# A transformer stack with an expert layer: routing through tables in device memory in place of one-hot matmuls

**Trace summary.** How to read it: one execution, slowest core, us unless ns; L and a number is a source line. 1 busy time by engine, 2 the same in 40 slices (tenths; PEclk the granted TensorE clock), 3 DMA queues, 4 the chain that set the end, 5 groups by cost and what they waited for, 6 DMA issues and landing times. The chain is left out here.

```text
span 1865.2 us, 26731 instructions
## 1 busy us (share of the span) xinstructions
PE 1514.8 (81%) x8776; PEld 842.6 (45%) x8776; DVE 973.3 (52%) x3623; ACT 756.1 (41%) x1555; POOL 483.4 (26%) x1187
## 2 busy tenths in 40 slices
PE   3887898898888898677668978988898888986776
PEld 1464464345633474233224644733464344642323
DVE  5233566464557537556414255556547483475662
ACT  1231364353444435445422223544434353354443
POOL 1001133231223314333301012233313242143332
PEclk9999899999988998878879988988998899988788
DMA  5004211312012210422010032222220213012220
GB/s 158 1 1 49 25 22 22 41 22 31 2 26 27 32 21 3 55 28 33 7 31 1 9 43 26 28 27 27 26 27 2 34 22 44 7 19 40 34 26 12
DMA packets 56856, 50.84 MB, mean 27 GB/s; under 512 B 6867, under 2 KB 54022, under 8 KB 56710
## 3 DMA queue, kind: packets, MB, share of 16 engines
q1 hardware_dynamic: 53430, 43.54, 18.6%
q10 hardware_dynamic: 3280, 5.52, 0.9%
HBM read 8.40 MB, written 2.10 MB: 6 GB/s over the span
## 5 line engine op out<-in xcount | busy, mean ns | idle before, releaser
L1046 DVE CUSTOM_DVE_ANT_0 ps<-ps,mask 128x512 f32<-128x512 f32 (+3 forms) x1024 | 485.4, 512 | 372.4 <-PE ps L1080 368.8
L834 ACT ACTIVATE prob<-ps 128x384 f32<-128x384 f32 (+1 forms) x768 | 389.1, 527 | 420.1 <-PE ps L1080 415.3
L725 POOL TENSOR_SCALAR_AFFINE_SELECT prob<-prob 128x128 f32<-128x128 f32 (+1 forms) x768 | 270.9, 358 | 836.2 <-ACT prob L834 829.3
L1080 PE MATMUL ps<-krep,qrep 96*128 96x512 bf16 (+3 forms) x1024 | 290.4, 327 | 138.6 <-DMA krep<-kpart 70.0
L1080 PE MATMUL ps<-qrep,krep 99*128 99x512 bf16 (+3 forms) x1024 | 287.1, 324 | 9.6 <-ACT prob L834 7.7
L1080 PEld LDWEIGHTS ps<-krep,qrep 96*128 96x128 bf16 x1024 | 97.7, 102 | 385.9 <-DVE qmax L1046 199.9
L1080 PE MATMUL ps<-dispt,rw_sb 128*128 128x512 f32 x448 | 205.0, 606 | 0.4
L1080 PE MATMUL ps<-prob,vaug 128*9 128x512 f32 (+3 forms) x2048 | 191.4, 474 | 0.0
L1046 DVE DVE_READ_ACCUMULATOR2_ANT qmax<- 128x1 f32 x1024 | 144.9, 142 | 0.0
L1080 PEld LDWEIGHTS ps<-dispt,rw_sb 128*128 128x128 f32 x448 | 85.0, 194 | 100.6 <-issue 96.1
L1080 PEld LDWEIGHTS ps<-qrep,krep 99*128 99x128 bf16 x1024 | 94.3, 104 | 48.0 <-ACT prob L834 28.0
(11 more groups left out here) (170 smaller groups left out, 1841.2 us busy)
## 6 DMA issues: line engine op xcount, KB each, us to landing
qrep<-qpart SPq DMA_DIRECT2D x288, 64.0 KB
krep<-kpart SPq DMA_DIRECT2D x288, 64.0 KB
ew_sb<-L_ffn_eW ACTq DMA_DIRECT2D x1, 2048.0 KB, 13.5
x<-L_attn_x SPq DMA_DIRECT2D x8, 256.0 KB, 3.7
out<-x SPq DMA_DIRECT2D x8, 256.0 KB, 5.0
rw_sb<-L_ffn_rW ACTq DMA_DIRECT2D x1, 1024.0 KB, 5.8
qrep<-mrow SPq DMA_DIRECT2D x64, 12.0 KB
rw_sb<-L_ffn_rW ACTq DMA_DIRECT2D x1, 256.0 KB, 2.8
```

The lines of the kernel that those rows point to most:

```text
L725: pool.affine_select(out=v, in_=v, compare_op=ALU.is_ge, fill=0.0, base=0, pattern=blocks_of + [[1, P]], channel_multiplier=-1).then_inc(c ...
L834: act.activation(prob[:, k % PRING, PROB_AT[b]:PROB_TO[b]], bank(B0 + score_bank(k, b), 0, width(b)), ACT.Exp).then_inc(ex, 1)
L1046: ins = dve.tensor_tensor_reduce(out=v, in0=v, in1=mask[:, T - size:T], scale=1.0, scalar=LOWEST, op0=ALU.add, op1=ALU.max, accum_out=qmax ...
L1080: return pe.matmul(o, left, right, start=start, stop=stop, skip_group_check=True)
```

**Starting point.**

- time, median of 3 runs: 1860.0 us (1859.53 to 1862.14)
- span of the profiled execution: 1865.2 us
- TensorE busy (its matmuls): 1514.8 us, 81%
- VectorE busy: 973.3 us, 52%
- ScalarE busy: 756.1 us, 41%
- GpSimd busy: 483.4 us, 26%, 1187 instructions
- DMA engines, mean share of the largest queue: 18.6%
- load of 256 KB of x, issue to landing, median: 3.7 us

**Computes.**

```python
x = x + 0.5 * experts(layernorm(x))
x = x + latent_attention(layernorm(x))          # 16 heads, causal
x = x + 0.5 * experts(layernorm(x))
x = x + 0.5 * channel_mix(layernorm(x))
x = x + chunk_attention(layernorm(x))           # 16 heads
x = x + 0.5 * channel_mix(layernorm(x))

def experts(x):                                  # E = 8, k = 2, per batch row T = 512
    capacity = int(T / E * 1.25)                 # 80
    h = relu(relu(x @ rW1 + rb1) @ rW2 + rb2)    # router, hidden size 512
    scales, e = top_k(softmax(h @ rW3 + rb3), k)
    pos = how many earlier choices of this batch row took the same expert
    slots[e, pos] = x where pos < capacity       # 8 x 80 = 640 slots of 128 channels
    out = relu(slots @ eW1 + eb1) @ eW2 + eb2    # per expert
    return sum over the k choices of scale * out[e, pos], 0 where pos >= capacity
```

**Change tried.** The one-hot matrices go. VectorE works out for each token and each of its two choices the number of its slot, and writes it into a table. GpSimd sends the tokens to a buffer in device memory with indirect DMAs (8 for each (m, s), each of 128 rows of 512 bytes); one plain DMA loads the buffer slot by slot, and five transposes bring it into the layout of the experts' input. The experts' outputs are stored by a plain DMA, and 8 more indirect DMAs fetch for each token the rows of its choices, which VectorE multiplies with the gates and adds to x in 8 operations of 128x128. The plan gets `send`, `load`, `keep` and `fetch` steps with `NEXT` between them. Not shown: the table arithmetic's buffers, the clearing of the device buffers at the start, waits that guard reused buffers, and the removal of `weight` (the multiplication by the gates) and of the copies of the turned matrices.

```diff
+        sent = [nc.dram_tensor(f"sent{s}", [SLOTS_B, C], F32) for s in range(PAIR)]
+        made = [nc.dram_tensor(f"made{s}", [SLOTS_B, C], F32) for s in range(PAIR)]
...
         def dispatch(m, s):
-            return ([("matrix", m, s, 0), ("matrix", m, s, 1), NEXT, ("matrix", m, s, 2), ("matrix", m, s, 3), ("disp", m, s),
-                     ("weight", m, s, 0), ("weight", m, s, 1), ("weight", m, s, 2), NEXT, ("weight", m, s, 3), NEXT])
-
-        def turned(m, s):
-            return [("dt", m, s, c) for c in range(SC)]
+            steps = [step for part in range(NT) for step in (("send", m, s, part), NEXT)]
+            return steps + [NEXT] * 2 + [("load", m, s)] + [NEXT] * 2 + [("disp", m, s), NEXT]
...
-            return steps + [NEXT] + [("eo", m, j) for j in range(3)] + [NEXT]
+            return steps + [NEXT] + [("eo", m, j) for j in range(3)] + [NEXT, ("keep", m), NEXT, NEXT]
 
         def combine(m, s):
             return [("comb", m, s), NEXT]
...
+        def fetches(m, s):
+            return [step for part in range(NT) for step in (("fetch", m, s, part), NEXT)]
...
-                    + interleave(dispatch(0, 0) + turned(0, 0), dispatch(0, 1)) + interleave(turned(0, 1), experts_norm(1, 0))
-                    + experts(0) + combine(0, 0) + interleave(prepare(0), router(1, 0)[:NC + 2])
-                    + to_logits(1, 0)[NC + 2:] + combine(0, 1) + from_logits(1, 0) + [("rep", 0, 1)])
+                    + interleave(dispatch(0, 0), dispatch(0, 1)) + experts_norm(1, 0)
+                    + experts(0) + fetches(0, 0) + fetches(0, 1) + router(1, 0)[:2 * NC + 1] + combine(0, 0)
+                    + interleave(prepare(0), to_logits(1, 0)[2 * NC + 1:]) + combine(0, 1) + from_logits(1, 0) + [("rep", 0, 1)])
...
-                interleave(experts_norm(m, 1), turned(m, 0)) + router(m, 1) + dispatch(m, 1) + turned(m, 1) + experts(m)
+                experts_norm(m, 1) + router(m, 1) + dispatch(m, 1) + experts(m) + fetches(m, 0) + fetches(m, 1)
                 + combine(m, 0) + interleave(mixing(p, 0), combine(m, 1) + mixing(p, 1)))
...
+                    def slots_loaded(m, s):
+                        sp.wait_ge(sent_out[s], 16 * ROWS_DMAS * (m + 1))
+                        sp.wait_ge(*took("h2", m, s, NC - 1))
+                        sp.dma_start(by_slots(s), sent[s][:, :].rearrange("(c p) n -> p c n", p=P)).then_inc(slots_in[s], 16)
+
+                    def outputs_kept(m):
+                        for s in range(PAIR):
+                            sp.wait_ge(*took("eo", m, 1 + s))
+                            if m:
+                                sp.wait_ge(fetched[s], 16 * ROWS_DMAS * m)
+                        for s in range(PAIR):
+                            sp.dma_start(made[s][:, :].rearrange("(c p) n -> p c n", p=P), eo[s]).then_inc(made_out[s], 16)
...
-                    def weight(m, s, t):
-                        if t % 2:
-                            return
-                        pool.wait_ge(disp_sb[s], NT * m + t + 1)
-                        if t < NT - 1:
-                            pool.wait_ge(disp_mm[s], (NT - 1) * m + t + 1)
-                        else:
-                            pool.wait_ge(*full("disp", m, s, 1))
-                        d = disp_of(m, s)[:, t, :].rearrange("p (e k) -> p e k", e=E)
-                        pool.tensor_tensor(d, d, gate[s][:, t, :].unsqueeze(2).broadcast_to([P, E, CAP]),
-                                           ALU.mult).then_inc(weighted[s], 1)
+                    def tokens_sent(m, s, part):
+                        if part == 0:
+                            pool.wait_ge(placed[s], m + 1)
+                            if m:
+                                pool.wait_ge(slots_in[s], 16 * m)
+                        for k in range(TOPK):
+                            at = k * NT + part
+                            pool.indirect_dma_start(
+                                out=sent[s][:, :], out_offset=bass.IndirectOffsetOnAxis(ap=slot_to[s][:, at:at + 1], axis=0),
+                                in_=xn[s][:, part, :], in_offset=None, bounds_check=SLOTS_B - 1,
+                                oob_is_err=False).then_inc(sent_out[s], 16)
+
+                    def rows_fetched(m, s, part):
+                        if part == 0:
+                            pool.wait_ge(made_out[s], 16 * (m + 1))
+                        for k in range(TOPK):
+                            at = k * NT + part
+                            pool.indirect_dma_start(
+                                out=fetched_of(m, s)[:, at, :], out_offset=None, in_=made[s][:, :],
+                                in_offset=bass.IndirectOffsetOnAxis(ap=slot_of[s][:, at:at + 1], axis=0),
+                                bounds_check=SLOTS_B - 1, oob_is_err=False).then_inc(fetched[s], 16)
...
+                        pool.wait_ge(fetched[s], 16 * ROWS_DMAS * 2 * PAIRS)
+                    pool.dma_reset(range(sems[0].num, sems[-1].num + 1))
...
-                    def matrix_turned(m, s, c):
-                        copy_step(dispt[s][:, c, :], bank(room("dt", m, s, c)), "dt", m, s, c)
...
-                        link(dve.scalar_tensor_tensor(keep[s][:, :, :], pos, float(CAP), chosen[s][:, :, :], ALU.is_lt, ALU.mult))
-                        dve.scalar_tensor_tensor(place[s][:, :, :], pos, 1.0, keep[s][:, :, :], ALU.add,
-                                                 ALU.mult).then_inc(taken[nth["pos", m, s] % 2], 1)
-                        link(dve.scalar_tensor_tensor(gate[s][:, :, :], gate[s][:, :, :], 0.5, keep[s][:, :, :], ALU.mult, ALU.mult))
-
-                    def matrix(m, s, t):
-                        dve.tensor_tensor(disp_of(m, s)[:, t, :].rearrange("p (e k) -> p e k", e=E),
-                                          slot_no[:, :].unsqueeze(1).broadcast_to([P, E, CAP]),
-                                          place[s][:, t, :].unsqueeze(2).broadcast_to([P, E, CAP]),
-                                          ALU.is_equal).then_inc(disp_sb[s], 1)
-
-                    def weight(m, s, t):
-                        if t % 2 == 0:
-                            return
-                        if t < NT - 1:
-                            dve.wait_ge(disp_mm[s], (NT - 1) * m + t + 1)
-                        else:
-                            dve.wait_ge(*full("disp", m, s, 1))
-                        d = disp_of(m, s)[:, t, :].rearrange("p (e k) -> p e k", e=E)
-                        dve.tensor_tensor(d, d, gate[s][:, t, :].unsqueeze(2).broadcast_to([P, E, CAP]),
-                                          ALU.mult).then_inc(weighted[s], 1)
+                        link(dve.tensor_tensor(over[s][:, :, :], pos, last_slot[:, :].unsqueeze(1).broadcast_to([P, NT, E]), ALU.is_ge))
+                        dve.scalar_tensor_tensor(spot[s][:, :, :], over[s][:, :, :], NOWHERE, pos, ALU.mult,
+                                                 ALU.add).then_inc(taken[nth["pos", m, s] % 2], 1)
+                        dve.wait_ge(*took("pos", m, s))
+                        link(dve.tensor_tensor(sel[s][:, :, :, :], sel[s][:, :, :, :],
+                                               spot[s][:, :, :].unsqueeze(1).broadcast_to([P, TOPK, NT, E]), ALU.mult))
+                        link(dve.tensor_reduce(slot[s][:, :, :], sel[s][:, :, :, :], AX.X, ALU.add))
+                        dve.tensor_copy(slot_to[s][:, :], slot[s][:, :, :].rearrange("p k t -> p (k t)"))
+                        dve.tensor_scalar(slot_of[s][:, :], slot[s][:, :, :].rearrange("p k t -> p (k t)"), float(SLOTS_B - 1), None,
+                                          ALU.min).then_inc(placed[s], 1)
+                        link(dve.scalar_tensor_tensor(gate[s][:, :, :], slot[s][:, :, :], float(SLOTS_B), gate[s][:, :, :], ALU.is_lt,
...
+                    def combined(m, s):
+                        i = PAIR * (m % PAIRS) + s
+                        dve.wait_ge(fetched[s], 16 * ROWS_DMAS * (m + 1))
+                        for k in range(TOPK):
+                            for t in range(NT):
+                                ins = dve.scalar_tensor_tensor(xs[i][:, t, :], fetched_of(m, s)[:, k * NT + t, :], gate[s][:, k, t:t + 1],
+                                                               xs[i][:, t, :], ALU.mult, ALU.add)
+                            if k == 0:
+                                link(ins)
+                        ins.then_inc(summed[s], 1)
+                        dve.wait_ge(summed[s], m + 1)
...
-                        rooms, w = [claim("disp", m, s, i) for i in range(2)], SLOTS_B // 2
-                        for t in range(NT):
-                            pe.wait_ge(disp_sb[s], NT * m + t + 1)
-                            for i in range(2):
-                                ins = mm(bank(rooms[i], 0, w), xn[s][:, t, :], disp_of(m, s)[:, t, i * w:(i + 1) * w], t == 0, t == NT - 1)
-                                if t == NT - 1:
```

(114 more changed lines are left out.)

17 lines of the change are left out of this document (8 added, 9 removed).

**Estimate beforehand.** TensorE was taken to bound the stretches with expert work among the heads. 1860 - 140 (relief) + 25 (masks) + 25 (round trips) + 40 (plan) + 10 (prologues) = 1820 us, 8 times in 10 between 1760 and 1905 us.

**Effect.** Change in run time: +15.8%.

The changed kernel took 2158.98 us (median of 4 runs, 2151.93 to 2166.2) beside 1861.07 us for the kernel before on the same chip: a ratio of 1.158, with a 95% interval of 1.155 to 1.162. It is 298 us slower.

A forecast was written before the change was run, and what follows sets the result against it.

The forecast's parts named there:

- The bound and the relief: Where expert work lies among the heads, TensorE sets the pace; removing dispatch, turning and combining work saves about 140 us.
- stretched plan: Second range of each pair, 42 ticks for about 55 steps: channel mix piles up in the last tick, costing 40 us.
- What an indirect DMA costs GpSimd: On GpSimd, 256 indirect DMAs at 1.0 to 1.4 us each, 260 to 360 us, in bursts of two per tick.
- What that costs the kernel: Among the heads, masks of 326 ns each wait on GpSimd behind the indirect DMAs, costing 25 us.
- The waits of the round trips: Send and load, keep and fetch bring waits of 1 to 2 us on in-order engines, costing 25 us.
- The prologue: In each prologue, 16 sends and 16 fetches in a row replace shorter work: 5 us each, 10 in all.
- The rival: An indirect DMA costs GpSimd 2 us or more, bounding head stretches and both prologues: about 1920 us; slower had chance 0.28.

**Why the prediction was wrong.**

The prediction was 1820 us, faster by 40 us; the kernel became 298 us slower, 2159 us. The main cause is the new traffic through device memory: with sends, loads, stores and fetches all left out, and everything else of the change kept, the kernel took 1766.9 us, so that the traffic alone costs 392 us. It has two parts. Replacing the 256 indirect DMAs, which hold GpSimd, by plain DMAs of SyncE brought the time from 2159.0 to 1977.0 us: 182 us. The other 210 us remain when SyncE issues: TensorE waited for the sent tokens for 173 us in that kernel, since the sends go and land right behind bursts of copies that lay out queries and keys. With two of 18 copies left, that wait was 36 us, and 80 of the 210 us remained.

- **The bound and the relief: right in kind, somewhat too large.** It said that TensorE sets the pace where expert work is laid among the heads, and that the removed matmuls would be worth 140 us. They were worth 116 us (1882.9 us with the stretched plan alone, 1766.9 us with the matmuls gone too and no traffic). Between these two kernels the matmuls' busy time fell by 176 us, but TensorE's wait for the copies rose from 65 to 121 us: as far as these two show it, the removed work had covered a part of that wait, which the prediction put at nothing. Its count of the removed work, 222 us, also left out a dispatch group of 32 matmuls with 9.1 us.
- **What an indirect DMA costs GpSimd: right. What that costs the kernel: wrong.** It put 1.0 to 1.4 us for each, and measured were 0.99 us (sends) and 1.03 us (fetches) in the mean, and 0.30 us to the next. From this it took 25 us of delay for the attention's masks. The exchange for plain DMAs gave 182 us, of which 31 us lie in the first prologue (188.3 us with indirect DMAs and 157.6 us with plain ones). Two such DMAs in a tick let GpSimd make a mask only every 2.8 to 3.2 us, through eight fetching ticks on end, and everything that GpSimd does for the heads stands in the same line: TensorE waited 72.4 us for the split row maxima, where it had been 3.8 us before, and 48.6 us for the masks. With half of the indirect DMAs the kernel took 2034.1 us, 125 us less. The prediction named the masks that wait, not the row maxima, and gave no working for its 25 us.
- **The waits of the round trips: the step that failed most.** It had "waits of 1 to 2 us on engines that take everything in order: 25 us". It was 210 us. The plan leaves only a few ticks between the last send and the transposes, and among the heads the send is not a matter of 1 to 2 us: in the kernel with plain DMAs a send of 256 KB took 10.1 us at the median, as it is issued right behind 64 KB copies of the next heads' queries and keys. With two of the 18 copies left, the send took 2.3 us and the distance to a kernel without any traffic fell from 210 to 80 us. The changed kernel shows the same by itself: the load that waits for its sends went 1.2 to 1.8 us after the last of them where no copies were about, and 10.2 to 10.6 us after it where a burst of copies had just been issued. For the landing of a send the 1 to 2 us were about right, but only where the DMA engines had nothing else to do. The prediction never asked what else they do in those stretches, and the profile of the kernel before had the sign: TensorE already waited 70.0 us for the copies.
- **The prologue: 10 us were put for both.** The first took 188.3 us in place of 141.5 us, the second 188.3 us in place of 143.2 us, so 92 us. Sixteen sends in a row are 20 us of GpSimd before TensorE has anything to do, and sixteen fetches another 21 us. Without any traffic the first prologue took 142.0 us, so this is the traffic's too, and contained in the 392 us.
- **The stretched plan: right in kind, too large.** 40 us were put for it; alone in the kernel before, the extra ticks cost 21 us.
- **The rival: the right place, the wrong condition.** It asked for 2 us of GpSimd for each indirect DMA before the kernel would become slower. 1.3 us were enough, since the waits did not come from GpSimd's sum of busy time, which was 31% of the span, and more than half of the traffic's cost (210 of 392 us) was not GpSimd's at all.

The sum as measured: 1861 + 21 (plan) - 116 (relief) + 182 (indirect DMAs) + 210 (round trips, 130 of them only together with the copies) = 2158 us. Its terms are the distances from one kernel to the next, so that it comes out by itself and proves nothing; what bears it are the waits that change with each step. Part of the loss is the clock: in the changed kernel TensorE's 7656 matmuls were busy for 1402.0 us at a mean granted clock of 0.783, without traffic the same number for 1352.4 us at 0.853. The Trainium skill (page "TensorE: Matmul & The Clock Gate", section "Part 1: The HAM clock gate (the "warmup" mystery)") states that an idle TensorE is clocked at 1.2 GHz and a busy one at 2.4 GHz; the trace agrees, with 0.50 granted in a stretch of 16 us in which TensorE worked for 1.7 us.

What was not separated: of the 182 us, how much is GpSimd's time and how much the sends' bytes, which the plain sends halve (the waits point at GpSimd: 119 us less waiting for it); of the 130 us, how much is the send's landing and how much its place in SyncE's order behind the copies; and what of the remaining 80 us is the trip's length and what SyncE's order of issue. The copies did not come later for the traffic: TensorE waited for them 121 us without any traffic, 117 us with plain and 120 us with indirect DMAs. Each experiment was timed twice, and for plain DMAs with two of the 18 copies the two timings lay 16 us apart.

**What to carry to other kernels.**

A step that is moved from TensorE to a table in memory is no longer a step of its work but two or three dependent transfers; before doing it, look at which transfers are already in flight at that place of the plan and put the wait behind them into the sum (here 10 us), not the transfer's own time on quiet DMA engines (here 1 to 2 us). An engine with a low busy share can still be the worst place for new work if short operations that others wait for are queued on it in order: compare the length of a burst with the distance at which its other results are needed. Ask too what the removed work was covering: here 56 us of waiting for copies came to light when it went. If such a change is made all the same, these runs speak for fewer and larger transfers, and for sends laid where no burst of copies is under way. More steps between send and use would be the next thing to try; no run here tested it.

**What the runs showed of the hardware.**

An indirect DMA of 128 rows of 512 bytes held GpSimd for 0.97 to 1.21 us (median 0.97 us for sends, 1.01 us for fetches) with 0.30 us to the next one. This hold was the same in the first prologue, with no copies about (0.97 us for most sends), and in a burst of copies (0.97 to 1.05 us). Its landing was not: sends whose last ended on GpSimd at 526.7 us let the load behind them go at 537.0 us, 10.3 us later, when copies on SyncE's queue had been issued until 527.2 us; in the first prologue, with no copies, the load went 1.2 us after the last send. The indirect sends run on a queue of their own (software, 3.4% of the DMA engines' time, beside 18.3% for SyncE's), and yet behind a burst they landed about as late as plain sends on the copies' own queue (10.1 us). The Trainium skill (page "DMA: Bandwidth & Descriptors", section "Issuing engines are not separate DMA queues") states that DMAs of all issuing engines run on the same 16 DMA engines and interleave. The trace agrees in this: a second queue did not spare the sends the wait.

Not expected was the size of that effect at low mean load: the largest queue took 18.3% of the DMA engines' time over the whole span, and a 256 KB store still took 10.1 us at the median in the kernel with all copies, and 2.3 us with two of 18 left. In the 16 us behind one burst the DMA engines were busy for a share of 0.45.
